# Attention outputs computed transposed into one PSUM bank, with the softmax division moved ahead of the transposes of the probabilities

## The diff under test

Each exp now also sums its row into rsum (accum_out). A new step, norm, takes the reciprocal on VectorE and multiplies Pr by it, before PT; PT waits for norm. AV swaps its operands: V (64 columns, the column of ones no longer used) is the stationary side and PT the moving side, so the result is O transposed, two rounds of a pair stacked in the lower and upper 64 partitions of one bank, ovb, which is taken from the ring of matrix banks (now four). The steps OT on TensorE and the evictions into O fall away; ScalarE and VectorE take OTh and OTl from ovb directly, one step earlier in the list, and the next pair of AV waits until OTl is written.

```diff
@@ -163,7 +163,7 @@
         PP = a("PP", [P, 2, 3, 4 * BM])
         Pr = PP[:, 0]
         PT = PP[:, 1]
-        rsum = a("rsum", [BM, 2, 4])
+        rsum = a("rsum", [BM, 3, 4])
         staged = ExitStack()
         pos2 = sb("pos2", [BM, EMB], F32, staged)[:]
         w_u_raw = sb("w_u_raw", [P, HK * EMB], F32, staged)
@@ -190,7 +190,7 @@
         gath = [r.rearrange("p (b e) -> p b e", e=EMB) for r in raw]
 
         bank = [ctx.enter_context(nc.psum_tensor(f"bank{i}", [P, 512], F32)) for i in range(8)]
-        mmb, tpb = bank[0:5], bank[5:8]
+        mmb, tpb, ovb = bank[0:4], bank[5:8], bank[4]
         hid = [b[:, 0:TILE] for b in bank[2:4]]
 
 
@@ -243,6 +243,10 @@
         s_mm = sem("s_mm")
         s_mmact = sem("s_mmact")
         s_exp = sem("s_exp")
+        s_norm = sem("s_norm")
+        s_av = sem("s_av")
+        s_ovhi = sem("s_ovhi")
+        s_ovlo = sem("s_ovlo")
         s_mmdve = sem("s_mmdve")
         s_ln1 = sem("s_ln1")
         s_ve1 = sem("s_ve1")
@@ -339,6 +343,8 @@
             for t in range(NQ + 7):
                 if t < NQ:
                     add("S", t)
+                if 1 <= t < NQ + 1:
+                    add("norm", t - 1)
                 if t - 1 in embed_at:
                     add("embedded", embed_at.index(t - 1))
                 if t - 1 in project_at:
@@ -360,12 +366,12 @@
                     add("x", t - 1)
                 if 2 <= t < NQ + 2:
                     add("PT", t - 2)
-                if t % 2 == 1 and 5 <= t < NQ + 5:
-                    add("OT", (t - 5) // 2)
                 if 3 <= t < NQ + 3:
                     add("AV", t - 3)
                 if 2 <= t < NQ:
                     add("exp", t)
+                if t % 2 == 0 and 4 <= t < NQ + 4:
+                    add("OT", (t - 4) // 2)
                 if t - 1 in project_at:
                     add("ln2", project_at.index(t - 1))
                 if t - 1 in embed_at:
@@ -408,11 +414,12 @@
 
             def __init__(self, steps, before, loops):
                 self.steps, self.loops = steps, loops
-                self.mm = [u for u in steps if u[0] in ("emb", "qa", "ka", "qb", "kb", "v", "rank", "S", "AV",
-                                                        "proj", "route")]
-                self.tp = [u for u in steps if u[0] in ("x", "xT", "PT", "OT", "x2T")]
+                self.mm = [u for u in steps if u[0] in ("emb", "qa", "ka", "qb", "kb", "v", "rank", "S", "proj",
+                                                        "route")]
+                self.tp = [u for u in steps if u[0] in ("x", "xT", "PT", "x2T")]
                 self.his = [u for u in self.tp if u[0] not in ("PT", "x2T")]
-                self.per = dict(mm=len(self.mm), tp=len(self.tp), hi=len(self.his))
+                self.per = dict(mm=len(self.mm), tp=len(self.tp), hi=len(self.his),
+                                ov=sum(u[0] == "OT" for u in steps))
                 for e in ("act", "dve", "exp"):
                     self.per[e] = sum(taker(u) == e for u in self.mm)
                     self.per["tp" + e] = sum(taker(u) == e for u in self.tp)
@@ -879,14 +886,15 @@
                         for h in range(4):
                             ins = act.activation(Pr[0:n, r, h * n:(h + 1) * n],
                                                  T.bank_of(("S", i))[0:n, h * n:(h + 1) * n], ACT.Exp,
-                                                 bias=nmax[0:n, r, h:h + 1], scale=SCALE)
+                                                 bias=nmax[0:n, r, h:h + 1], scale=SCALE,
+                                                 accum_out=rsum[0:n, r, h:h + 1])
                         ins.then_inc(s_exp, 1)
                     if kind == "PT":
                         s, r = i // 4, i % 3
                         n = NS[s]
                         tp_full(act, T, g, use)
                         if i >= 3:
-                            mm_full(act, T, g, ("AV", i - 3))
+                            act.wait_ge(s_av, g * NQ + i - 2)
                         act.activation(PT[0:n, r, 0:4 * n], T.bank_of(use)[0:n, 0:4 * n], ACT.Copy
                                        ).then_inc(s_tpact, 1)
                     if kind == "OT":
@@ -894,8 +902,11 @@
                         n = NS[s]
                         if i >= 2:
                             mm_full(act, T, g, ("proj", s - 1))
-                        take_hi(T, g, use, OTh[:, half * 4:half * 4 + 4, 0:n],
-                                T.bank_of(use)[:, 0:4 * n].rearrange("p (m t) -> p m t", m=4))
+                        if T is LOOP and i == 0:
+                            act.wait_ge(s_walo2, 1)
+                        act.wait_ge(s_av, g * NQ + 2 * i + 2)
+                        act.activation(OTh[:, half * 4:half * 4 + 4, 0:n],
+                                       ovb[:, 0:4 * n].rearrange("p (m t) -> p m t", m=4), ACT.Copy).then_inc(s_ovhi, 1)
                     if kind == "x2T":
                         tp_full(act, T, g, use)
                         if i >= 2:
@@ -1080,7 +1091,7 @@
                 use = ("PT", i)
                 s, r = i // 4, i % 3
                 n = NS[s]
-                mm_done(pe, T, g, ("S", i))
+                pe.wait_ge(s_norm, g * NQ + i + 1)
                 tp_free(pe, T, g, use)
                 for h in range(4):
                     ins = pe.transpose(T.bank_of(use)[0:n, h * n:(h + 1) * n], Pr[0:n, r, h * n:(h + 1) * n],
@@ -1088,29 +1099,19 @@
                 ins.then_inc(s_tp, 1)
 
             def values(T, g, i):
-                use = ("AV", i)
+
                 s, half, par, r = i // 4, i % 4 // 2, i % 2, i % 3
                 n = NS[s]
                 if i % 4 == 0:
                     mm_done(pe, T, g, ("v", 2 * s + 1))
                 tp_done(pe, T, g, ("PT", i))
-                mm_free(pe, T, g, use)
+                if par == 0:
+                    pe.wait_ge(s_ovlo, T.before(g, "ov") + i // 2 + 1)
                 for h in range(4):
-                    ins = pe.matmul(T.bank_of(use)[0:n, h * (HD + 1):(h + 1) * (HD + 1)],
-                                    PT[0:n, r, h * n:(h + 1) * n], V[0:n, s, (half * 4 + h) * 2 + par, :],
+                    ins = pe.matmul(ovb[par * HD:par * HD + HD, h * n:(h + 1) * n],
+                                    V[0:n, s, (half * 4 + h) * 2 + par, 0:HD], PT[0:n, r, h * n:(h + 1) * n],
                                     start=True, stop=True)
-                ins.then_inc(s_mm, 1)
-
-            def o_transposes(T, g, i):
-                use = ("OT", i)
-                s, half = i // 2, i % 2
-                n = NS[s]
-                mm_done(pe, T, g, ("AV", 2 * i + 1))
-                tp_free(pe, T, g, use)
-                for m in range(4):
-                    ins = pe.transpose(T.bank_of(use)[:, m * n:(m + 1) * n],
-                                       O[0:n, half * 4 + m].rearrange("p a d -> p (a d)"), ident[0:n, 0:n])
-                ins.then_inc(s_tp, 1)
+                ins.then_inc(s_av, 1)
 
             def project(T, g, s):
                 use = ("proj", s)
@@ -1120,7 +1121,7 @@
                 half_done = T is LAST and s == NSUB - 1
                 if not half_done:
                     mm_free(pe, T, g, use)
-                tp_done(pe, T, g, ("OT", 2 * s + 1))
+                pe.wait_ge(s_ovlo, T.before(g, "ov") + 2 * s + 3)
                 for m in range(HK // 2 if half_done else 0, HK):
                     ins = three(T.bank_of(use)[0:n, 0:EMB], OTh[:, m, 0:n], OTl[:, m, 0:n],
                                 Wuh[:, m, :], Wul[:, m, :], m == 0, m == HK - 1)
@@ -1129,7 +1130,7 @@
             def project_half(T, g, s):
 
                 use = ("proj", s)
-                tp_done(pe, T, g, ("OT", 2 * s))
+                pe.wait_ge(s_ovlo, T.before(g, "ov") + 2 * s + 2)
                 mm_free(pe, T, g, use)
                 for m in range(HK // 2):
                     three(T.bank_of(use)[0:NS[s], 0:EMB], OTh[:, m, 0:NS[s]], OTl[:, m, 0:NS[s]],
@@ -1162,8 +1163,6 @@
                         p_transposes(T, g, i)
                     if kind == "AV":
                         values(T, g, i)
-                    if kind == "OT":
-                        o_transposes(T, g, i)
                     if kind == "proj_half":
                         project_half(T, g, i)
                     if kind == "proj":
@@ -1539,29 +1538,23 @@
                         dve.wait_ge(s_rm, g * NQ + i + 1)
                         dve.tensor_scalar(nmax[0:n, r, :], rowmax[0:n, r, :], -SCALE, None, ALU.mult
                                           ).then_inc(s_nm, 1)
-                    if kind == "AV":
-                        s, half, par = i // 4, i % 4 // 2, i % 2
+                    if kind == "norm":
+                        s, r = i // 4, i % 3
                         n = NS[s]
-                        mm_full(dve, T, g, use)
-                        ov = T.bank_of(use)[0:n, 0:4 * (HD + 1)].rearrange("p (h d) -> p h d", h=4)
```

(25 more changed lines are left out.)

## The program it belongs to

```python
q, k, v = x @ w_q, x @ w_k, x @ w_v            # 16 heads of 64, q and k scaled
dot = jnp.where(causal, q @ k.T, -inf)
att = jax.nn.softmax(dot, axis=-1)
out = (att @ v).reshape(bs, n, h * hd) @ w_u + b_u
...
h = h + attention(layernorm(h))
h = h + moe_top2_of_8(layernorm(h))            # router, gate/up/out matmuls of 8 experts
```

## Where the time went without the edit

| what | value |
|---|---|
| time, median of 3 | 487.42 us (486.84 to 488.76) |
| profiled execution, its own time | 487.47 us |
| its span in the profile | 485.7 us |
| mean granted TensorE clock | 0.955 of full speed |
| PE busy | 422.8 us, 87% |
| DVE busy | 248.8 us, 51% |
| ACT busy | 214.1 us, 44% |
| POOL busy | 155.9 us, 32% |

### Profiler output for the unedited kernel

How to read it: one execution, slowest core, us unless ns; L and a number is a source line. 1 busy time by engine, 2 the same in 40 slices (tenths; PEclk the granted TensorE clock), 3 DMA queues, 4 the chain that set the end, 5 groups by cost and what they waited for, 6 DMA issues and landing times.

```text
span 485.7 us, 10079 instructions
## 1 busy us (share of the span) xinstructions
PE 422.8 (87%) x3150; PEld 387.5 (80%) x3150; DVE 248.8 (51%) x818; ACT 214.1 (44%) x556; POOL 155.9 (32%) x149
## 2 busy tenths in 40 slices
PE   1779999999999999999999999843999999999910
PEld 1668889997889998888998888833999999999910
DVE  3771574742474742474742566472454555554553
ACT  2356653425653425663524655610354344445300
POOL 4123031210031310031310163644066236655474
PEclk9979999999999999999999999975899999999985
DMA  7999931000020000001240010034527835421245
GB/s 186 354 367 370 343 117 28 3 2 0 27 71 27 0 0 0 0 23 29 93 166 1 1 37 20 2 118 152 195 68 250 282 130 191 154 81 65 80 133 162
DMA packets 37483, 52.54 MB, mean 108 GB/s; under 512 B 4246, under 2 KB 30623, under 8 KB 37308
## 3 DMA queue, kind: packets, MB, share of 16 engines
q1 hardware_dynamic: 26392, 32.38, 19.8%
q0 software_dynamic: 6448, 15.19, 9.9%
q10 hardware_dynamic: 4612, 4.59, 3.0%
HBM read 30.37 MB, written 21.75 MB: 107 GB/s over the span
## 4 chain that ended last, share of the span: by engine, by line
PE 65%; issue 12%; DVE 6%; ACT 5%; DMA 5%; POOL 4%; SPq 1%; ACTq 1%; POOLq 0%; DVEq 0%
PE bank L970 15%; PE bank L972 13%; PE bank L971 13%; PE bank L1075 8%; PE bank L1099 5%; PE bank L1086 3%; PE bank L1070 2%; DMA X<-in_x_dram 2%; POOL raws L796 2%; PE bank L1204 2%; PE bank L1111 1%; PE bank L979 1%; ACT PP L880 1%; DMA xs<-Xs 1%; ACT Wph L919 1%
## 5 line engine op out<-in xcount | busy, mean ns | idle before, releaser
L1536 DVE TENSOR_REDUCE rowmax<-bank 114x4 f32<-114x456 f32 (+1 forms) x48 | 27.6, 576 | 57.3 <-PE bank L1075 55.5
L713 POOL DMA_INDIRECT Xs<-xn,pos_i x24 | 27.1, 1127 | 91.1 <-DVE pos_i L1382 85.0
L880 ACT ACTIVATE PP<-bank,nmax 114x114 f32<-114x114 f32 (+1 forms) x192 | 50.5, 356 | 7.0 <-DVE nmax L1540 7.0
L1075 PEld LDWEIGHTS bank<-KT,QT 64*114 64x114 f32 (+1 forms) x384 | 37.8, 165 | 10.7 <-issue 10.7
L1075 PE MATMUL bank<-KT,QT 64*114 64x114 f32 (+1 forms) x384 | 45.8, 259 | 0.0
L730 POOL TENSOR_TENSOR Wgl<-raws,Wgh 128x1024 fp32r<-128x1024 f32 x8 | 19.1, 2393 | 74.9 <-ACT Wgh L919 54.1
L1099 PE MATMUL bank<-V,PP 114*114 114x65 f32 (+1 forms) x384 | 40.7, 249 | 0.0
L1099 PEld LDWEIGHTS bank<-V,PP 114*114 114x114 f32 (+1 forms) x384 | 38.3, 169 | 0.0
L1639 DVE SCALAR_TENSOR_TENSOR bank<-bank,bcols,gact 128x384 f32<-128x384 f32 x36 | 22.5, 625 | 29.2 <-ACT gact L934 16.1
L869 ACT ACTIVATE V<-bank 114x512 f32<-114x512 f32 (+1 forms) x24 | 14.3, 597 | 46.4 <-PE bank L972 46.3
L939 ACT ACTIVATE hTh<-bank 128x384 fp32r<-128x384 f32 x36 | 17.7, 492 | 32.6 <-DVE bank L1639 32.6
(11 more groups left out here) (238 smaller groups left out, 1268.9 us busy)
## 6 DMA issues: line engine op xcount, KB each, us to landing
Xs<-zero SPq DMA_DIRECT2D x1, 12288.0 KB, 40.3
X<-in_x_dram SPq DMA_DIRECT2D x24, 144.0 KB
xs<-Xs SPq DMA_DIRECT2D x9, 384.0 KB, 3.1
Xs<-ysb ACTq DMA_DIRECT2D x9, 384.0 KB, 3.9
raws<-in_L_ffn_W_gate_dram POOLq DMA_DIRECT2D x6, 512.0 KB, 5.5
raws<-in_L_ffn_W_up_dram POOLq DMA_DIRECT2D x6, 512.0 KB, 6.5
raws<-in_L_ffn_W_out_dram POOLq DMA_DIRECT2D x6, 512.0 KB, 8.4
H<-out_dram SPq DMA_DIRECT2D x1, 1152.0 KB, 5.6
```

Source lines behind the costliest of these rows:

```text
L713: pool.indirect_dma_start(out=Xs, out_offset=bass.IndirectOffsetOnAxis(ap=pos_i[0:NS[s], k, s:s + 1], axis=0), in_=xn2[0:NS[s], s, :], in_ ...
L880: ins = act.activation(Pr[0:n, r, h * n:(h + 1) * n], T.bank_of(("S", i))[0:n, h * n:(h + 1) * n], ACT.Exp, bias=nmax[0:n, r, h:h + 1], sc ...
L1075: ins = pe.matmul(dst[0:n, h * n:(h + 1) * n], QT[r, half * 4 + h, t], KT[r, half * 4 + h, t], start=False, stop=(h == 3))
L1536: dve.tensor_reduce(rowmax[0:n, r, :], T.bank_of(use)[0:n, 0:4 * n].rearrange("p (h k) -> p h k", h=4), AX.X, ALU.max).then_inc(s_rm, 1)
```

## Forecast, written ahead of the run

The prediction took TensorE as the limit, busy 83.2 of 85 us at full clock. Its terms, -7.8 + 5 + 6.5 + 1, made about +5, so 492 us, 8 times in 10 within 484 to 499.

## Timing with the edit

New time over old: 1.0639, so slower.

| | before | after |
|---|---|---|
| time, median | 487.13 us (486.08 to 488.76) | 519.84 us (515.59 to 529.82) |
| ratio | | 1.0639, 95% interval 1.0557 to 1.0721 |
| PE busy | 422.8 us | 450.7 us |
| DVE busy | 248.8 us | 261.7 us |
| ACT busy | 214.1 us | 233.5 us |

The change made the kernel 32.7 us slower by the two medians. The ratio leaves out the longest of the four executions after (529.82 us, mean granted clock 0.91 where the others had 0.933 to 0.942), which counts as slow; without it the median is 518.37 us, 31.2 us above the kernel before.

The account below looks back on a forecast made before the run.

Parts of the forecast that it names:

- Output transposes removed, minus 7.8 us: TensorE in the attention: 96 output transposes go, 6.3 us for three groups and 1.5 for the last.
- AV dearer by 5 us: AV on TensorE streams 114 columns, not 65; growth bounded at 9.4 us, the lighter load saves part: plus 5.
- Bank waits, 6.5 us: TensorE's kb 5 and kb 7 wait for exps of the first and second scores: 1.6 us a group, plus 6.5.
- The row sums taken as free but for that: Exp on ScalarE: row sums named only as possibly lengthening the bank wait beyond 0.8 us; no term of their own.
- VectorE's multiplications matter only as latency, and the transposes' wait for them stays hidden: Division before PT: VectorE busy 46.6 of 85 us, PT's wait for norm a whole step later; no cost in the sum.
- The single output bank, 1 us: Output bank passes ScalarE, behind an exp, and VectorE before the next AV pair; mostly covered by other matmuls: plus 1.
- strongest way to the other side: AV costs no more, following its load of 64; bank waits partly absorbed: 483.5 us; faster by over 0.5% given 0.17.

## Review

### Why the sign was right and the size wrong

Measured: from 487.1 to 519.8 us, 32.7 us slower (518.4 us and 31.2 us without the longest execution), where 5 us slower and at most 499 us had been forecast. The sign was right because the forecast had the new wait for a bank at the right place. Its size was wrong because that wait was put at half of what it cost, and because the row sums and the division on VectorE, each 6 us by itself, were counted as hidden.

The largest single cause is the matrix ring's fifth bank, given to the attention outputs. With four banks the projection of K's columns called kb 5 gets the bank of the first scores, and kb 7 that of the second, so TensorE must wait until ScalarE has done their four exps: eight waits of 1.0 us, 8.2 us in the profile after, none before. With the exp moved ahead of one eviction, so that the bank is free in time and nothing else differs, the changed kernel took 507.0 us: 11.4 of the 31.2 us, with what the clock gave back. The other way round, the kernel before with the same waits and the same row sums, and nothing else of the change, took 498.3 us, 12.3 us more; with the waits alone it took 494.1 us, 8.1 us more.

Point by point:

- **Output transposes removed, minus 7.8 us.** The work is gone: four transposes had taken 0.39 us at 114 tokens, and 24 such fours left the list. The gain was never seen, since the next term takes it whole.
- **AV dearer by 5 us.** Mis-sized. Eight AV instructions went from 0.76 to 0.93 us at 114 tokens and from 0.54 to 0.68 us at 76: 32 x 0.17 + 16 x 0.14 = 7.7 us, where 5 had been forecast and 9.4 us, from the scores, as the upper bound. At 114 tokens they now take nearly what the scores take, 0.93 for 0.98 us, with 64 stationary columns for 114. The lighter load saved 0.05 us of the 0.98. Removal and growth cancel, 8.4 against 7.7 us.
- **Bank waits, 6.5 us.** Mis-sized: the place and the mechanism were right, the size was about half of what was measured. The wait was put at 0.8 us; it is 1.0 us (0.7 to 0.8 us without the row sums) because each exp carries an accumulator read and exps of 114x114 start 0.33 instead of 0.24 us apart. Nothing was given back at that place: rounds 0 to 2 of a group took 2.56 us more (6.02 + 6.77 for 4.72 + 5.51), 10.2 us in four groups, the clock's share not counted.
- **The row sums taken as free but for that.** Wrong. Alone in the kernel before they cost 5.8 us (491.8 for 486.0 us): 2.6 us of it because scores wait for the longer exps and for the evictions behind them at the start of each group; the profile has most of the rest in the last group, where the clock fell for a short stretch.
- **VectorE's multiplications matter only as latency, and the transposes' wait for them stays hidden.** This step failed. With the exp moved, leaving out the division took the kernel from 507.0 to 500.7 us. In the first three groups (5.0 us of it) the two new operations, reciprocal and multiplication, 0.17 and 0.63 us a round ahead of other work in VectorE's order, make it late with the low parts of x, whose bank of the ring of three the transposes of the probabilities want (six waits, 2.6 us, and none without the division); rounds 4 to 5 and 6 to 7 took 4.09 and 3.79 us with division, 3.49 and 3.06 us without. In the last group the multiplication of 0.47 us took up to 2.6 us: it started 0.09 us into a GpSimd operation of 2.35 us and ended 0.33 us after it. The Trainium skill, "SBUF — State Buffer", section "Who interferes with whom", says that a tensor_tensor with both inputs in SBUF contends with GpSimd's reads; the trace agrees (2.59 us for 0.47 us). The multiplication into O that it replaces had one input in PSUM.
- **The single output bank, 1 us.** Too small as far as is known. With its eviction ahead of the exp, the kernel of 507.0 us took 501.2 us. The 5.8 us lie in the last group, where little other work covers the way through ScalarE and VectorE; AV stood for 1.5 us there, and for 0.2 us with the eviction first. But two other things changed with it: the multiplications there took 0.47 and 0.94 us where they had met GpSimd for 2.59 and 2.22 us, and the half clock after 320 us was shorter. What the bank costs by itself stays open.
- **The clock was not in the sum at all.** Before, TensorE ran at 2.4 GHz from 38 to 320 us. After, the profiled execution fell to 1.2 GHz for about 10 us behind the bank waits in three of four groups. Rounds 2 to 4 of a group took 11.2 us at it and 6.5 us without; 0.6 us came back in the next round, so that a group took 82.3 us for 78.2, 4 us more. The clock was low again in the last group's thin end. This is the longest of the four executions, with a mean clock of 0.91; the others had 0.933 to 0.942, and 0.955 was the kernel before. As an estimate from mean clock and span, they spent 60 to 70 us at the low clock, the profiled one 95 us and the kernel with the exp moved mostly 52 us, so they had one or two such falls each and not three.

  With the wait removed the clock held from 38 to 320 us. But the kernel before with the same waits kept the full clock there, and 0.955 in all four executions. So the waits are needed for the fall between 38 and 320 us, as their removal shows, and are not enough for it; what else of the change tips it stays open.

  TensorE's idle time does not tell: in the two stretches of 2 us that hold the waits it was busy for 0.97 and 0.98 us in the groups that fell, in the second group of the same profile, which did not, and, to 0.01 us, in the first three groups of the kernel before with waits and row sums.

  The Trainium skill, "TensorE: Matmul & The Clock Gate", section "What's actually happening", has the gate watch activity free of the kernel's own timing, so that the moment varies from run to run; by that rule the same place can fall in one group and not in another, which the second group of this profile agrees with.

What the forecast called its strongest way to the other side, AV as cheap as before because its time follows the stationary columns (483.5 us; its sum gives 483.6), did not happen: at 0.93 us AV lies near the 0.98 us of the scores, which have the same 114 moving columns.

The shares for the division and the output bank were found in the changed kernel with everything else but the wait for the exp in place, that of the row sums alone in the kernel before. They meet in the last group and need not add up; no run took two of them away together, so of the 20 us beside the bank waits only the single steps are shown, and they overlap: the eviction put first also took the multiplication out of GpSimd's way.

### What to carry to other kernels

When a buffer leaves a ring, write down for each later use whose buffer it now gets, above all for the use with the longest hold (here scores, held through an exp), and move the release in the owner's order before moving work: one swapped line was worth 11.4 us of the 31.2. On an engine that is 98% busy (TensorE before, 83.2 of 85 us in the middle of the attention) count every hand-over that a change adds as a wait until a row shows its cover, and count a clock that falls behind such waits as part of the risk. Before a multiplication moves from PSUM input to two SBUF inputs, look in the trace for long GpSimd operations beside it.

### What the runs showed of the hardware

- An exp with accum_out appears as two instructions; the read is 0.20 to 0.25 us long but overlaps, and exps of 114x114 from PSUM start 0.33 instead of 0.24 us apart. 192 of them cost 5.8 us on a kernel whose ScalarE is 44% busy. Before, four exps that start at 119.84 us have the next operation 0.95 us behind their start:

```profile
120.79 0.45 ACT L865 ACTIVATE QT<-bank 128x304 f32<-128x304 f32 x1
```

- The two instructions of an fp32 matmul with 114 moving columns each take about 0.12 us in a row, both with 114 stationary columns on 64 rows (0.98 us for eight) and with 64 on 114 rows (0.93 us for eight); with 65 moving and 114 stationary columns on 114 rows it was 0.095 us (0.76 us for eight).
- A VectorE operation of 76x4 elements, 0.17 us elsewhere, lasted 2.35 us beside a GpSimd operation on SBUF in the kernel with the exp moved; the multiplication of 76x304 went from 0.47 to 2.59 us. The first ended within 0.02 us of GpSimd's operation, the second 0.33 us after it.

```profile
312.53 2.37 POOL L737 TENSOR_TENSOR Wgl<-raws,Wgh 128x1024 fp32r<-128x1024 f32 x1 [5.01 <-ACT Wgh L847]
312.57 2.35 DVE L1539 TENSOR_SCALAR nmax<-rowmax 76x4 f32<-76x4 f32 x1
```

- Eight waits of 1.0 us on a busy TensorE left the clock at full in one kernel and stood ahead of 10 us at half clock in another, in three places of four; the idle time there was the same to 0.1 us.
